# Two mixture-of-experts layers around an attention layer: statistics taken between logits, four shared pairs moved, result rows stored by ScalarE

**Profile.** How to read it: one execution, slowest core, us unless ns; L and a number is a source line. 1 busy time by engine, 2 the same in 40 slices (tenths; PEclk the granted TensorE clock), 3 DMA queues, 4 the chain that set the end, 5 groups by cost and what they waited for, 6 DMA issues and landing times.

```text
span 700.4 us, 9337 instructions
## 1 busy us (share of the span) xinstructions
PE 567.0 (81%) x2712; PEld 459.5 (66%) x2712; DVE 331.2 (47%) x998; ACT 280.1 (40%) x609; POOL 297.2 (42%) x356
## 2 busy tenths in 40 slices
PE   2685899999799989987786989999889999999000
PEld 1575888888687767764544566767778888778000
DVE  4262552211023485957777769584743133333232
ACT  4414353455346454633333224245444524445000
POOL 3017777600037153016445677500006773630574
PEclk9997999999899999996666699879999999999555
DMA  9992444655457342112111222311426754875354
GB/s 286 371 361 76 138 161 151 216 163 160 134 166 218 120 121 83 47 37 60 32 45 31 83 85 81 110 49 31 121 77 198 231 172 152 257 237 180 99 165 127
DMA packets 81215, 98.66 MB, mean 141 GB/s; under 512 B 8016, under 2 KB 72720, under 8 KB 81168
## 3 DMA queue, kind: packets, MB, share of 16 engines
q1 hardware_dynamic: 68880, 64.50, 29.3%
q0 software_dynamic: 12288, 33.57, 15.0%
HBM read 46.40 MB, written 51.64 MB: 140 GB/s over the span
## 4 chain that ended last, share of the span: by engine, by line
PE 64%; DVE 15%; ACT 5%; POOL 5%; DMA 4%; issue 4%; SPq 1%; POOLq 0%; DVEq 0%; ACTq 0%
PE g_ps L484 23%; PE side L484 21%; PE y_ps L484 11%; PE t_ps L487 4%; POOL g_sb L998 3%; PE side L487 3%; ACT xn L717 3%; DMA hb<-slots_in 2%; PE a_ps L487 2%; DVE stats L809 2%; DMA g_sb<-slots_out,slot 1%; DVE x_all L880 1%; POOL scl L972 1%; DVE qk_sb L916 1%; DMA sw_d<-L_ffn_sw_down 1%
## 5 line engine op out<-in xcount | busy, mean ns | idle before, releaser
L998 POOL DMA_INDIRECT g_sb<-slots_out,slot x128 | 128.0, 1000 | 145.3 <-issue 98.1
L786 DVE TENSOR_TENSOR prod<-prod,g_ps 128x256 f32<-128x256 f32 x112 | 46.4, 415 | 229.5 <-ACT prod L693 229.4
L484 PE MATMUL g_ps<-w_all,hT 128*128 x624 | 153.7, 390 | 1.2 <-ACT hT L681 1.0
L984 POOL DMA_INDIRECT slots_in<-xn,slot x128 | 126.3, 987 | 54.9 <-issue 38.3
L484 PEld LDWEIGHTS g_ps<-w_all,hT 128*128 128x128 f32 x624 | 116.3, 196 | 20.5 <-issue 7.1
L693 ACT ACTIVATE prod<-g_ps 128x256 f32<-128x256 f32 x112 | 42.5, 379 | 141.0 <-PE g_ps L484 141.0
L484 PE MATMUL y_ps<-w_all,aT 128*128 x312 | 81.6, 383 | 1.7 <-ACT y_sb L708 0.9
L717 ACT ACTIVATE xn<-x_all,scl 128x256 f32<-128x256 f32 x96 | 49.6, 590 | 44.1 <-POOL scl L974 44.1
L484 PE MATMUL side<-hA,qk_w 128*128 128x512 f32 x128 | 65.1, 657 | 2.5 <-ACT hA L741 2.5
L708 ACT ACTIVATE y_sb<-y_ps 128x512 f32<-128x512 f32 x80 | 46.9, 586 | 34.2 <-PE y_ps L484 33.1
L971 POOL TENSOR_SCALAR scl<-mv 128x4 f32<-128x4 f32 x16 | 3.4, 210 | 134.5 <-DVE mv L812 134.2
(11 more groups left out here) (101 smaller groups left out, 769.1 us busy)
## 6 DMA issues: line engine op xcount, KB each, us to landing
hb<-slots_in SPq DMA_DIRECT2D x76, 256.0 KB, 3.1
slots_out<-y_sb SPq DMA_DIRECT2D x76, 256.0 KB, 2.1
slots_in<-nrm SPq DMA_DIRECT2D x2, 4992.0 KB, 19.5
x_all<-L_attn_x SPq DMA_DIRECT2D x8, 512.0 KB, 6.6
out<-x_all SPq DMA_DIRECT2D x8, 512.0 KB, 3.4
slots_in<-xn,slot POOLq DMA_INDIRECT x128, 2.4
g_sb<-slots_out,slot POOLq DMA_INDIRECT x128, 3.0
g_sb<-L_ffn_w_gate SPq DMA_DIRECT2D x8, 128.0 KB, 3.4
```

The lines of the kernel that those rows point to most:

```text
L484: return nc.tensor.matmul(dst, a, b, start=start, stop=stop, skip_group_check=True)
L786: V.tensor_tensor(prod[:, q % PROD_RING, 0:n], prod[:, q % PROD_RING, 0:n], up, ALU.mult).then_inc(mul_done, 1)
L984: G.indirect_dma_start(out=slots_in[s], out_offset=bass.IndirectOffsetOnAxis(ap=slot[:, s, c, t:t + 1], axis=0), in_=xn[:, tile_of(s, t)], ...
L998: G.indirect_dma_start(out=g_sb[:, r, c], out_offset=None, in_=slots_out[s], in_offset=bass.IndirectOffsetOnAxis(ap=slot[:, s, c, t:t + 1] ...
```

**Starting point.**

| what | us |
|---|---|
| time, median of 3 runs | 697.97 (697.54 to 699.61) |
| the profiled execution's own time | 702.16 |
| its span in the trace | 700.4 |
| TensorE (PE) busy in the span | 567.0 (81%) |
| VectorE (DVE) busy | 331.2 (47%) |
| GpSimd (POOL) busy | 297.2 (42%) |
| ScalarE (ACT) busy | 280.1 (40%) |
| mean granted TensorE clock, share of full | 0.885 |

**Computes.**

```python
x = x + 0.5 * ffn(layernorm(x))
x = x + attn(layernorm(x))
x = x + 0.5 * ffn(layernorm(x))

def ffn(x):
    h = rmsnorm(x) * rms_weight
    probs = softmax(h @ router_w); topv, topi = top_k(probs, 2); topv /= sum(topv)
    moe = sum over the two experts e of topv * ((silu(h @ w_gate[e]) * (h @ w_up[e])) @ w_down[e])
    return moe + (silu(h @ sw_gate) * (h @ sw_up)) @ sw_down

def attn(x):   # 16 heads of 16
    q, kv = x @ W_q.T, x @ W_kv.T
    qf, kvf = fft of each head, each normalised to length 1
    return real(ifft(qf * cumsum(kvf over tokens))) @ W_o.T
```

**Change tried.** Three things change. In `plan()` the second sequence's statistics of the first layer (VectorE) are placed between the first sequence's logit groups, with the scaling and applying following separately, and the routing of sequence 0 stands after the last of these statistics. In `slots()` only four of the eight shared pairs of the last layer's second sequence stay ahead of its routed pairs, with empty slots in place of the other four, which follow the routed pairs. The store of a routed pair's result rows is issued by ScalarE, directly behind its eviction of these rows, and no longer by SyncE.

```diff
+AHEAD = 4
@@ slots()
-    row += [None] * (last1 // THIRDS + 1 - len(row)) + shared_pairs(2, 1)
+
+    row += [None] * (last1 // THIRDS + 1 - len(row)) + shared_pairs(2, 1)[:AHEAD]
     row += [None] * ((last1 + 3 + NT * 3 // 2) // THIRDS - len(row))
     fourth = len(row)
-    row += routed_pairs(2, 1)
+    row += routed_pairs(2, 1) + shared_pairs(2, 1)[AHEAD:]
@@ plan()
     out = [op for g in range(GROUPS) for op in norm(0, g, "stat")]
-    out += norm(0, 0, "scale", "apply") + [("shared",)] + norm(0, 1, "scale", "apply") + turned(0)
-    out += norm(0, 2, "scale", "apply") + turned(1) + logits(0) + norm(0, 3, "scale", "apply") + turned(2) + logits(1)
-    out += norm(1, 0) + turned(3) + logits(2) + norm(1, 1) + logits(3) + [("route", 1, 0)] + norm(1, 2) + norm(1, 3)
+    rest = ("scale", "apply")
+    out += norm(0, 0, *rest) + [("shared",)] + norm(0, 1, *rest) + turned(0) + norm(0, 2, *rest) + turned(1) + logits(0)
+    out += norm(1, 0, "stat") + norm(0, 3, *rest) + turned(2) + logits(1) + norm(1, 1, "stat") + turned(3)
+    out += norm(1, 0, *rest) + logits(2) + norm(1, 2, "stat") + norm(1, 1, *rest) + logits(3) + norm(1, 3, "stat")
+    out += norm(1, 2, *rest) + [("route", 1, 0)] + norm(1, 3, *rest)
@@ SyncE
-                elif name == "D" and PAIRS[op[1]][0] == "R":
-                    q = op[1]
-                    _, f, s, j, n = PAIRS[q]
-                    r = r_no[q] % Y_RING
-                    sp.wait_ge(y_done, q + 1)
-                    sp.dma_start(slots_out[s][2 * j * P:(2 * j + n) * P, :].rearrange("(b p) d -> p b d", p=P), y_sb[:, r, 0:n]
-                                 ).then_inc(y_out[r], 16)
@@ ScalarE
-                    n = PAIRS[q][4]
+                    _, f, s, j, n = PAIRS[q]
                     r = r_no[q] % Y_RING
                     act_e.wait_ge(d_done, q + 1)
                     if r_no[q] >= Y_RING:
                         act_e.wait_ge(y_out[r], 16 * (r_no[q] // Y_RING))
                     A.activation(y_sb[:, r, 0:n], y_ps[:, 0:n], ACT.Copy).then_inc(y_done, 1)
+                    act_e.wait_ge(y_done, q + 1)
+                    act_e.dma_start(slots_out[s][2 * j * P:(2 * j + n) * P, :].rearrange("(b p) d -> p b d", p=P), y_sb[:, r, 0:n]
+                                    ).then_inc(y_out[r], 16)
```

**After the run.** Run time went down by 3.5%.

| | before | after |
|---|---|---|
| time, median of 10 executions each, us | 699.69 | 676.13 |
| ratio | | 0.9651, 95% interval 0.9616 to 0.9686 |
| span of the profiled execution, us | 700.4 | 670.4 |
| mean granted TensorE clock | 0.885 | 0.906 |

The ratio corresponds to 24 us. Ratios compare fast executions alone, so the slow one of after (683.1 us) is not in it. The two profiled spans differ by 30 us: the profiled execution of after (672.25 us) would stand at the quick end of its ten (671.8 to 683.1), that of before (702.16 us) above the middle of its ten (697.1 to 704.5).

A forecast was written before the change was run, and what follows sets the result against it. After the start stage TensorE was taken as the limit, so the gain there carries to the end. The terms 10 + 6 + 2 - 1.5 gave about 16.5 us less: 681 us, range 673 to 690.

The forecast's parts named there:

- the gain at the start: First layer's start: with early statistics two TensorE waits, 5.85 and 7.95 us, shrink; 10 of 13.8 us taken back.
- the moved shared pairs: Last routed pairs, started at 578.0: could start 5 us earlier, but idling, low clock and shared pairs between make it nil.
- the later load waits: Last routed stage: two smaller load waits should give 2 us.
- the charge for the statistics: Start: two statistics groups now come before the routing, so only 10 of the 13.8 us are taken back.
- Loads past stores: Second sequence's first routed pairs: loads go out earlier with stores on ScalarE, ending a 4.17 us wait and half clock: 6 us.
- ScalarE's price: About 0.36 us per store on ScalarE: room in the pure routed stages, 1.5 us charged in all in the attention stages.
- slower case: Stores hold ScalarE's evictions 0.5 us more in all 80 pairs, end drains 4 us later: about 705 us; slower 0.04.
- the low clock after the idle: Start of the last routed pairs: four shared pairs do not fill the time; TensorE idles and may lose 2 us.
- two shared steps between the last routed ones: End of the last layer: two shared pairs now stand between the last routed steps, 1.89 us each.

**Why the time fell, and which terms of the forecast were mis-sized.**

The forecast was 681 us (673 to 690), 16.5 us less than before. Measured were 676.1 us against 699.7 us, a ratio of 0.9651 (0.9616 to 0.9686), 24 us. The direction and the range held, the size fell short: the gain at the start was priced too low, the moved shared pairs were priced at nothing, and one term that was counted (the later load waits) is not tied to the change.

**The main cause is the order at the start.** With the second sequence's statistics taken early, and nothing else changed, the time fell to a ratio of 0.9775 (0.9686 to 0.9863), 15.8 of the 24 us, and the first routed pair's gate matmuls began at 105.1 us, before 121.5 us. TensorE had waited 5.85 us for ScalarE's eviction behind the second sequence's first normalisation, and 7.95 us for another behind the last two groups' normalisation. Moving the last transpose group ahead alone removed the first wait (first routed gate 6.4 us earlier, ratio 0.9883); placing the late statistics ahead of the routing alone removed the second (9.2 us earlier, ratio 0.9904).

**The step that failed here is the size: 10 us forecast, 16.6 us measured** up to the first routed pair's gate in the traces of before and after. The forecast kept 10 of the 13.8 us of waits, charging the rest for the statistics ahead of the routing, and left out what the waits do to the clock. The windows up to that point show both (columns: window, its length, busy time and count of PE, PEld, DVE, ACT and POOL, granted TensorE clock, DMA share, GB/s), first of before, then of after:

```profile
0.00:45.80 45.80, 22.26 (x100) 20.80 (x100) 17.04 (x107) 18.32 (x35) 10.05 (x28) 1.00 1.03 339
45.80:121.40 75.60, 65.33 (x322) 57.50 (x321) 33.60 (x135) 28.56 (x71) 52.90 (x60) 0.91 0.44 150
```

```profile
0.00:41.60 41.60, 22.24 (x100) 20.86 (x101) 20.37 (x123) 20.60 (x40) 13.57 (x36) 1.00 1.02 336
41.60:104.90 63.30, 59.97 (x322) 52.88 (x322) 30.16 (x119) 26.71 (x66) 45.60 (x47) 1.00 0.57 195
```

TensorE's idle time (length less busy time, both windows) falls from 33.8 to 22.7 us, by 11.1; so the charge for the statistics was 2.7 us, and 3.8 had been set. But the same 422 matmuls also take 82.2 us and not 87.6: 5.4 us, all of it in the second windows, with the granted clock at 1.00 and not 0.91. Behind the 7.95 us wait 16 small matmuls took 3.55 us, without it 1.85 us. The Trainium skill says in TensorE: Matmul & The Clock Gate (Part 1) that the throttled state is the default and activity releases it, with 1.2 and 2.4 GHz as the two states; the trace agrees, with these 3.55 and 1.85 us.

The clock's part belongs to the second wait alone. With only the transposes moved ahead, TensorE was busy 86.8 us up to the first routed gate (0.8 less than before) and idle 5.5 us less; with only the late statistics moved, busy 81.9 us (5.7 less) and idle 3.5 us less. The first wait lies where 16 small matmuls took 3.55 us ahead of the wait too (at 18.8 and 24.1 us in before), so it had no full clock to lose; the granted clock printed as 1.00 for the first windows does not fit these durations and is not used. Before's second window also holds a low stretch from 86 to 92 us (granted clock 0.72), behind a wait of 2.05 us for VectorE. In after the same wait stands at 70.27 us, and the clock stays at 1.00; so what a wait costs in clock was not the same each time.

**Loads past stores: forecast 6 us, measured 5.0 to 5.2 us.** With the stores moved to ScalarE and nothing else changed, the attention's first statistics came 5.2 us earlier, of which 0.2 us stood before any store; the 4.17 us wait for the second sequence's first routed load and the half clock behind it were gone. With the stores left on SyncE and only three loads placed ahead of two of them the wait went too (7.0 us earlier at that point, of which 0.6 stood before; ratio 0.9866, 0.9778 to 0.9954, against 0.9877, 0.9816 to 0.9938, with the stores moved): it was the order of one engine's list.

**The later load waits: forecast 2 us for freeing the loads, measured 1.5 us, but not by that.** Two waits of TensorE for routed loads in the last stage (1.48 and 0.84 us) fell to 0.8 us together in after. With the late statistics alone moved at the start, and every store and load as before, they fell to 0.4 us, with the transpose group alone to 0.7 us, and with the stores alone moved only to 1.0 us. So this term came near its number by luck; what brings these waits stays open.

**ScalarE's price: forecast 1.5 us in the attention stages, bounded only.** With the stores moved alone, ScalarE's next eviction waited behind the issue 54 times, 27.5 us in all. In the pure routed stage that cost TensorE nothing; where the second sequence's first routed pairs begin, TensorE waits 1.00 us for ScalarE's eviction, and 0.39 us with only the loads placed ahead. In the attention stages a price cannot be told from the 4 us by which that stretch varies between the traces. The two ways of freeing the loads differ by 1.8 us at the attention's first statistics, in favour of the stores on SyncE, and by 0.4 us already at the first routed gate. The timed ratios' intervals overlap, so the price in the whole kernel stays open. The forecast's slower case, about 705 us, does not come out of its own figures: 0.5 us on 80 pairs and 4 us are 44 us, which on 681 make 725.

**The moved shared pairs: forecast nil, measured about 2.7 us in the traces, 4.5 us in time (ratio 0.9936, 0.9896 to 0.9976).** This step failed. That the last layer's second sequence would begin its routed pairs 5 us earlier was right (5.3 us at the first transposes, with this move alone). The charges were too high: 2 us for the low clock after the idle, measured 1.3; and 3.8 us for two shared steps between the last routed ones, measured 1.3, since in before TensorE stood waiting there for 0.77 and 0.88 us. What is left is 4.0 us at the second routed gate, less 1.2 in after (1.4 with the move alone) behind the last full routed gate. The rest of the 4.5 us is not shown to be the move's, as the trace of the move alone also lacks the two later load waits.

**The parts do not quite add.** Alone they give 15.8, 8.6 and 4.5 us, 28.9 in all, the change 24; the intervals of the parts are that wide. The profiled spans do the same (21.2, 8.2 and 5.7, 35.1 in all, against 30.0), and there the place can be seen. From the attention's first statistics to the last layer's second routed gate of sequence 0 only the store's issuer is changed, yet the stretch takes 315.4 us before and with the move alone, 315.6 us with the late statistics alone, 313.5 us with the stores alone moved, and 311.2 to 311.5 us with the statistics alone, with the transpose group alone, with the loads placed ahead, and with all. The later load waits behave likewise. Of the 5.1 us that the spans' parts give too much, these two stretches hold 4.8. At one place it is the clock, 1.6 us for the same 16 matmuls of before and of after, behind the same wait:

```profile
337.16 3.56 PE L484 MATMUL side<-cst,sq 128*128 128x32 f32 x16 [1.96 <-DVE sq L925]
```

```profile
312.27 1.97 PE L481 MATMUL side<-cst,sq 128*128 128x32 f32 x16 [1.96 <-DVE sq L925]
```

Such a gain is not shown to belong to an edit, and it comes once even if two parts each bring it. Without these two stretches (3.9 and 1.6 us) the trace of after is ahead by 16.6 at the start, 5.1 at the loads and 4.0 less 1.2 at the move: 24.5 us.

**What to carry to other kernels.**

Price a wait of TensorE by the wait and by the matmuls behind it at the lower clock, where they would otherwise run at the higher one: here 11.1 us of idle time taken away brought 5.4 us more, all of it from one of two waits. In SyncE's list a store that waited for a result held up the later loads (4.17 us on TensorE here); look for the load whose issue follows a late store, and place it ahead or give the store to another engine. Before charging for steps put between others, check whether the engine waits there already. Before crediting an edit with a gain, look whether the stretch also changes in kernels that do not touch it.

**What the runs showed of the hardware.**

The same 256 KB store took a median of 3.6 us from issue to landing from ScalarE's queue and 2.1 us from SyncE's; with the stores alone moved it was 3.5 us (1.7 to 7.0). On ScalarE it runs beside SyncE's loads, which no longer wait for it; that this is why it lands later was not tested. The loads took 3.1 us in before and with the stores alone moved. ScalarE's own issue took 0.37 us each, and in the pure routed stage it cost TensorE nothing (49.0 of 49.0 us busy from 130 to 179 us with the stores alone moved, as in before).

A stretch that no edit touches differed between the traced executions by as much as one of the three parts was worth (315.4 us in before and 311.2 us with the statistics alone, in the attention stages). Each kernel was traced once, so whether the kernel or the execution decides it stays open.
